# Score operands of an attention layer kept octet by octet: K spread in 32-byte runs, Q in 2 KB rows

## The diff under test

K's and Q's turned rows are copied to SBUF in another order of tokens, so that the two tokens that stay side by side in a run are the inner index. K's spread then writes 64 runs of 16 elements per row where it wrote 8 runs of 128, so that an octet of K is 128 contiguous elements. Q's spread writes one row of 1024 elements per partition, and the matmul reads an octet of Q as 8 runs of 16 elements. Before, both were read with a step of 8 elements. The constant `order`, with which the transposes permute the tokens, is made by one instruction in place of two, and two waits count one less.

```diff
@@ -244,8 +244,8 @@
             def spread_k(s, i):
 
                 sp.wait_ge(rows_out, 8 * s + 2 * i + 1)
-                src = rows[:, 0].rearrange("p (x n) -> p x n", x=8)
-                dst = KT[:, i % 2].rearrange("p (x a n) -> p a x n", x=8, a=2)
+                src = rows[:, 0].rearrange("p (z n) -> p z n", z=P // 2)
+                dst = KT[:, i % 2].rearrange("p (z a n) -> p a z n", z=P // 2, a=2)
                 for a in range(2):
                     for row in (0, 2 * D):
                         sp.dma_start(dst[row:row + 2 * D, a], src[2 * D * a:2 * D * (a + 1)]).then_inc(kT_in[i % 2], 16)
@@ -253,8 +253,8 @@
             def spread_q(s, i):
 
                 sp.wait_ge(rows_out, 8 * s + 2 * i + 2)
-                src = rows[:, 1].rearrange("p (x n) -> p x n", x=8)
-                dst = QT[:, i % 2].rearrange("p (x a n) -> p a x n", x=8, a=2)
+                src = rows[:, 1]
+                dst = QT[:, i % 2].rearrange("p (a n) -> p a n", a=2)
                 for a in range(2):
                     at = 2 * D * a
                     sp.dma_start(dst[0:2 * D, a], src[at:at + 2 * D]).then_inc(qT_in[i % 2], 16)
@@ -365,9 +365,10 @@
                     pe.wait_ge(qT_in[i % 2], 192 * s + 96 * (i // 2) + 96)
                 wait_if_any(pe, af_ready, 16 * s + n)
 
-                k_oct, q_oct = (t[:, i % 2].rearrange("p (i c l) -> p i l c", i=2, l=8)[:, j // 2] for t in (KT, QT))
+                k_oct = KT[:, i % 2].rearrange("p (n c) -> p n c", n=OCT)
+                q_oct = QT[:, i % 2].rearrange("p (a n q c) -> p n q a c", a=2, n=OCT, q=4)
                 for m in range(4):
-                    last = pe.matmul(sc[:, m], k_oct[:, 4 * (j % 2) + m], q_oct[:, 4 * (j % 2) + m], start=True, stop=True)
+                    last = pe.matmul(sc[:, m], k_oct[:, 4 * j + m], q_oct[:, 4 * j + m], start=True, stop=True)
                 last.then_inc(sc_done, 1)
 
             def weigh(s, i, j):
@@ -459,7 +460,7 @@
                         if more and (i, g) in turned:
                             turn_x(s + 1, turned[i, g])
 
-            pe.wait_ge(consts_made, 7)
+            pe.wait_ge(consts_made, 6)
             for i in range(TILES):
                 turn_x(0, i, first=True)
             pe.wait_ge(xT_ready, TILES)
@@ -482,7 +483,7 @@
         def _(dve):
             def own_token():
 
-                dve.wait_ge(consts_made, 7)
+                dve.wait_ge(consts_made, 6)
                 dve.tensor_reduce(parity[:], ident32[:].rearrange("p (a u) -> p u a", u=2), AX.X,
                                   ALU.add).then_inc(blocks_ready, 1)
                 dve.wait_ge(blocks_ready, 1)
@@ -869,8 +870,8 @@
 
                 tiles = 2 * s + (i - 1) // 2 + 1
                 wait_if_any(act, (kT_in, qT_in)[j][(i - 1) % 2], (64, 96)[j] * tiles)
-                act.copy(rows[:, j].rearrange("p (x m t) -> p x m t", x=8, m=PAIRED),
-                         tp[j][:].rearrange("p (m x t) -> p x m t", x=8, m=PAIRED)).then_inc(rows_out, 1)
+                act.copy(rows[:, j].rearrange("p (z m u) -> p z m u", u=2, m=PAIRED),
+                         tp[j][:].rearrange("p (m z u) -> p z m u", u=2, m=PAIRED)).then_inc(rows_out, 1)
 
             def gelu(s, f):
                 p = f // 2
@@ -1027,11 +1028,10 @@
                                    pattern=[[-1, P]], channel_multiplier=1).then_inc(consts_made, 1)
                 pool.affine_select(out=minus_ident[:], in_=minus_ident[:], compare_op=ALU.is_equal, fill=0.0, base=0,
                                    pattern=[[-1, P]], channel_multiplier=1).then_inc(consts_made, 1)
-                for i in range(2):
-                    o3 = order[:, 64 * i:64 * i + 64].rearrange("p (q u l) -> p q u l", q=4, u=2)
-                    pool.affine_select(out=o3, in_=o3, compare_op=ALU.is_equal, fill=0.0, base=-16 * i,
-                                       pattern=[[-32, 4], [-1, 2], [-2, 8]],
-                                       channel_multiplier=1).then_inc(consts_made, 1)
+                o3 = order[:].rearrange("p (n q u) -> p n q u", q=4, u=2)
+                pool.affine_select(out=o3, in_=o3, compare_op=ALU.is_equal, fill=0.0, base=0,
+                                   pattern=[[-2, 16], [-32, 4], [-1, 2]],
+                                   channel_multiplier=1).then_inc(consts_made, 1)
                 b3 = blocks[:].rearrange("p (a b) -> p a b", b=32)
 
                 pool.affine_select(out=b3, in_=b3, compare_op=ALU.is_ge, fill=0.0, base=0,
```

## The program it belongs to

```python
# x: (8, 1024, 512) f32; W_qkv (512, 1536), b_qkv (1536,), w_up (2048, 512), w_down (512, 2048)
xn = layernorm(x)
qkv = (xn @ W_qkv + b_qkv).reshape(B, N, 3, 16, 32)
q, k, v = qkv[:, :, 0] * 32 ** -0.5, softmax(qkv[:, :, 1], -1), qkv[:, :, 2]
attn = einsum('bnhd,bngd->bnhg', q, k)          # 16 x 16 head scores for each token by itself
att = einsum('bnhg,bngd->bnhd', attn, v)
def ternary_linear(x, w):
    w_t = sign(w) * (abs(w) > 0.5 * mean(abs(w)))
    return (x / (rms(x) + 1e-8)) @ w_t.T
ffn = ternary_linear(gelu(ternary_linear(xn, w_up)), w_down)
return x + att.reshape(B, N, C) + ffn
```

## Baseline

| | before |
|---|---|
| median of three runs | 1847.95 us (1847.91 to 1848.36) |
| profiled execution, span | 1846.1 us |
| TensorE matmul busy | 1800.1 us, 98% |
| VectorE, ScalarE, GpSimd busy | 1413.6, 1088.4, 997.5 us |
| granted TensorE clock | 9 tenths or more in all slices |
| TensorE in the chain of work that ended last | 94%, of it the scores 13% |
| score matmuls (L370) | 1024, mean 410 ns each |
| transposes of K and Q (L357) | 1024, mean 220 ns each |
| eviction of a turned tile (L872, ScalarE) | 128, mean 1005 ns |
| DMA packets, of them under 512 B | 293630, 274016 |
| VectorE, ScalarE busy from 986 to 1006 us, a scoring phase | 15.68 us, 14.27 us |

### Its profile

One profiled execution on the slowest core, in us unless ns is written; L12 is line 12 of the kernel. 1 busy time (PEld: TensorE's weight loads), 2 busy tenths in 40 slices (PEclk: granted clock), 3 DMA queues, 4 the chain that ended last, 5 costly groups with the idle time before them and its releaser, 6 DMA issues.

```text
span 1846.1 us, 32768 instructions
## 1 busy us (share of the span) xinstructions
PE 1800.1 (98%) x11328; PEld 947.7 (51%) x11328; DVE 1413.6 (77%) x2018; ACT 1088.4 (59%) x1520; POOL 997.5 (54%) x868
## 2 busy tenths in 40 slices
PE   1999999999999999999999999999999999999999
PEld 0555454555545555454555545555454554545554
DVE  7787786868868687786868878687786868868675
ACT  4774656647465574755647465574655746566573
POOL 2165573745737365573645737456473654737455
PEclk9999999999999999999999999999999999999999
DMA  7021221303122131222203122131221313122021
GB/s 290 17 76 47 69 58 57 68 23 80 50 66 57 30 80 45 68 51 58 68 27 80 51 63 57 33 81 45 68 51 41 77 35 79 46 68 57 24 67 47
DMA packets 293630, 113.43 MB, mean 61 GB/s; under 512 B 274016, under 2 KB 274016, under 8 KB 293088
## 3 DMA queue, kind: packets, MB, share of 16 engines
q1 hardware_dynamic: 293600, 113.04, 22.9%
HBM read 29.10 MB, written 16.78 MB: 25 GB/s over the span
## 4 chain that ended last, share of the span: by engine, by line
PE 94%; DVE 3%; issue 2%; ACT 1%; DMA 0%; POOL 0%; DVEq 0%; ACTq 0%; POOLq 0%
PE proj L328 26%; PE ud L398 24%; PE ud L345 23%; PE sc L370 13%; PE ov L381 3%; PE tp L357 3%; PE tp L315 2%; DVE region L671 0%; PE ud L408 0%; DVE region L680 0%; PE tp L302 0%; DVE region L618 0%; DMA x_next<-in_L_attn_x_dram 0%; ACT region L879 0%; ACT wdT L843 0%
## 5 line engine op out<-in xcount | busy, mean ns | idle before, releaser
L328 PE MATMUL proj<-wq,xT 128*128 128x512 f16 x2304 | 531.7, 380 | 20.5 <-issue 20.5
L398 PE MATMUL ud<-wdT,region 128*128 128x512 f16 x2048 | 501.1, 380 | 0.0
L345 PE MATMUL ud<-xT,wuT 128*128 128x512 f16 x2048 | 480.0, 379 | 2.0 <-ACT region L879 2.0
L1089 POOL TENSOR_TENSOR region<-region 128x512 f16<-128x512 f32 x256 | 325.6, 1277 | 122.7 <-ACT region L916 122.1
L328 PEld LDWEIGHTS proj<-wq,xT 128*128 128x128 f16 x2304 | 225.8, 99 | 288.6 <-issue 23.5
L345 PEld LDWEIGHTS ud<-xT,wuT 128*128 128x128 f16 x2048 | 198.1, 99 | 219.2 <-ACT region L879 3.8
L916 ACT CAST region<-region 128x512 f16<-128x512 f32 x256 | 159.2, 622 | 248.2 <-DVE region L660 248.2
L398 PEld LDWEIGHTS ud<-wdT,region 128*128 128x128 f16 x2048 | 192.0, 100 | 186.0
L370 PE MATMUL sc<-region 128*128 128x128 f16 x1024 | 281.6, 410 | 2.3 <-DVE region L660 2.1
L1100 POOL TENSOR_TENSOR region<-region 128x512 f32<-128x512 f32 x112 | 143.0, 1276 | 234.5 <-DVE region L680 234.5
L671 DVE TENSOR_SCALAR region<-region 128x1024 f16<-128x1024 f32 x128 | 134.8, 1053 | 167.7 <-ACT region L879 167.7
(11 more groups left out here) (127 smaller groups left out, 2114.1 us busy)
## 6 DMA issues: line engine op xcount, KB each, us to landing
region<-region SPq DMA_DIRECT2D x384, 128.0 KB, 2.9
x_next<-in_L_attn_x_dram SPq DMA_DIRECT2D x16, 1024.0 KB, 5.3
region<-region SPq DMA_DIRECT2D x256, 64.0 KB, 2.3
out_dram<-region SPq DMA_DIRECT2D x64, 256.0 KB, 2.0
region<-in_L_ffn_w_up_dram SPq DMA_DIRECT2D x4, 1024.0 KB, 15.4
region<-in_L_ffn_w_down_dram SPq DMA_DIRECT2D x4, 1024.0 KB, 15.0
region<-in_L_attn_W_qkv_dram SPq DMA_DIRECT2D x4, 768.0 KB, 8.4
bias<-in_L_attn_b_qkv_dram SPq DMA_DIRECT2D x1, 768.0 KB, 11.7
```

The lines of the kernel that those rows point to most:

```text
L328: last = pe.matmul(proj[n % 2][:], xT[:, part, c, i * P:(i + 1) * P], wq16[:, wpart, c, col * C:(col + 1) * C], start=(k == 0), stop=(k == ...
L345: last = pe.matmul(ud[f % 2][:], wuT[:, c, f * P:(f + 1) * P], xT[:, part, c, :], start=(c == 0 and part == 0), stop=(c == CC - 1 and part ...
L398: last = pe.matmul(ud[i % 2][:], hT[:, part, f, i * P:(i + 1) * P], wdT[:, f, :], start=(f == 0 and part == 0), stop=(f == FC - 1 and part ...
L1089: pool.tensor_tensor(a_lo[:, 4 * j:4 * j + 4].rearrange("p a b -> p (a b)"), af[:, j % 2], a_hi[:, 4 * j:4 * j + 4].rearrange("p a b -> p ...
```

## Timing with the edit

The edit cost 2.9% of the run time.

| | before | after |
|---|---|---|
| median | 1847.93 us | 1901.47 us (1900.2 to 1902.68) |
| ratio to before | | 1.0291, 95% interval 1.0276 to 1.0305 |
| profiled execution, span | 1846.1 us | 1899.8 us |
| TensorE matmul busy | 1800.1 us | 1669.5 us |
| mean granted TensorE clock | 1.000 | 0.978 |

What follows compares the result with a forecast made beforehand. TensorE was taken to bound the kernel, holding 94% of the chain that ended last. Shorter scores (177 us off) gave about 1672 us, plus 56 us for K's spread, 1728; predicted 1725 us, range 1675 to 1960.

Steps and rivals of the forecast that it cites:

- scores without the step of 16 bytes: Score matmuls on TensorE: run like the transposes, 0.69 us less per piece, times 256 pieces, 177 us off, about 1672 us.
- K's spread: Added cost of K's 32-byte packets: 3.5 us lost before tile 3's scores in each of 16 groups, 56 us.
- the way to a slower kernel that the forecast told: Mostly fixed packet cost: K's spread 20 us a tile, some 30 us lost per group, about 2150 us; slower given 0.34.
- The time of K's spread: DMA queue, per tile: 2.7 us if cost goes by bytes, 20 us if all fixed; the middle, 10 us, was taken.
- The wait that follows: Tile 3's first scores, behind 10 us for K and 4 for Q, start near 930: 3.5 us lost per group.
- VectorE should stay just under TensorE: Scoring phases: VectorE works 78% and ScalarE 71%, and both should stay just under TensorE; no time added.

## Looking back

### Why the prediction was wrong

The forecast was 1725 us and faster; the kernel took 1901.5 us, slower by 2.9%. The forecast took off 177 us (scores without the step of 16 bytes), which gives about 1672 us, added 56 us (K's spread), and put VectorE's part at nothing. **The main cause of the outcome is that two costs took back more than the 177 us: waits of the faster scores behind VectorE's work, 134 us, and K's spread in runs of 32 bytes, 95 us.** 1672 + 134 + 95 = 1901 us. Of the 176 us between forecast and measurement 134 are the first, which wasn't in the sum, and 39 the second, 95 instead of 56 (the forecast's own sum was 1728). The time lies inside the range that was given, 1675 to 1960 us, by luck: the way to a slower kernel that the forecast told was a costlier spread, not VectorE.

**K's spread in runs of 32 bytes turned the remaining gain into a loss.** With that spread written in long rows and all else as after the change (K's elements are then of other tokens), the kernel took 1806.5 us, 95 us less, and was faster than before; with the spread put alone into the kernel before, it took 1924.6 us, 77 us more. The bytes are the same; the cost comes from one place: the first scores of tile 3, in the down-projections, stand close behind that tile's transposes. After the change 16 waits, one per group, of 5.0 us each stand there, 80.2 us in all:

```profile
PE sc L371 <- issue: 80.2, 16, 5.3
```

**The gain on the score matmuls was forecast rightly.** A piece of four score matmuls went from 0.93 us to 0.22 us from its start to the next (0.24 forecast, where its transposes of 58 ns give 0.23). The Trainium skill, Advanced Engine Details and Errata, section SBUF Cachelines, says that reads which take a new 16-byte line at every access are slower; this trace agrees, since a step of 16 bytes on both operands took 232 ns a matmul and contiguous K with 32-byte runs of Q about 55 ns.

**The time of K's spread came out near the forecast, by luck.** The forecast took 10 us for K's spread of a tile, halfway between a cost by bytes (2.7 us) and a fixed cost per packet (20 us); no row spoke for the middle. The issue of K's four DMAs took 8.4 us and the first of Q's was held 2.5 us behind them, 10.9 us; in the spread 54 GB/s at a share of 0.74 over 16 engines is 32 / 54 x 16 x 0.74 = 7.0 ns of an engine for a packet, where one of 256 bytes took about 20 ns. The Trainium skill, DMA: Bandwidth & Descriptors, section Why small descriptors are slow (HBM only), says that transfers from SBUF to SBUF do not suffer from small descriptors; here they do, 54 GB/s against 183, and the measurement decides.

**The wait that follows was sized too small.** The forecast put 3.5 us in front of tile 3's scores; it was 5.0 us. In one group after the change K's spread began 3.7 us after the first of K's transposes (937.00 to 940.69), where 1.9 us were reckoned and the kernel before had 2.5 (914.13 to 916.60): ScalarE, after a wait of 1.64 us for VectorE, came to the copy only at 939.7. From K's first issue to the scores it took 15.6 us, where 14 were reckoned: 10.9 us until Q's first DMA was let go, and 4.7 us for Q's six, which are issued one by one. TensorE was ready 14.4 us after those transposes, not 12.4, because it had itself waited 1.8 us for masks: 3.7 + 15.6 - 14.4 = 4.9 us.

**The clock was left out of the sum.** In each of the 16 waits of 5 us, or just behind it, the granted clock fell to 0.50, the level of 1.2 GHz, stayed there for 3.4 us in seven groups and for 6.8 us in the other nine, and was then 1.00 again. The down-projections behind the wait average 394 ns instead of 379. With K's spread in long rows TensorE's busy time is 27.9 us less (1641.6 against 1669.5), and the mean clock 0.999 instead of 0.978. The Trainium skill, TensorE: Matmul & The Clock Gate, Part 1, says that the array has these two levels and is set to the lower one after idleness; the trace agrees. So the spread costs 80.2 + 27.9 - 12.9 = 95.2 us, where 12.9 us is what the waits for masks shrank behind these waits (96.9 instead of 109.8 us). This fits the 95 us between the two kernels.

**The step that failed worst was "VectorE should stay just under TensorE".** The forecast read it from busy shares, VectorE 78% of a scoring phase before, and gave it no term in the sum. VectorE does its work in a fixed order, and a score piece may only start when the mask of the piece before has read the one buffer. As long as four scores took 0.93 us, the mask came in time (one wait of 2.1 us in the whole kernel); with 0.22 us TensorE comes early and waits. Even without the long waits the kernel took 1806.5 us, 134 us above the 1672 us that the shorter scores would give by themselves, and 109.8 us of waits for the mask stood in front of the scores. The timeline of VectorE after the change, in one phase (start, time, instruction):

```profile
1025.03 0.73 DVE L672 TENSOR_SCALAR region<-region 128x1024 f16<-128x1024 f32 x1 [1.63 <-ACT region L880]
1025.80 2.07 DVE L674 SCALAR_TENSOR_TENSOR region<-region 128x1024 f16<-128x1024 f32 x1
1027.79 0.68 DVE L661 TENSOR_TENSOR region<-sc,blocks 128x512 f32<-128x512 f32 x1
```

```profile
1025.06 0.39 PE L371 MATMUL sc<-region 128*128 128x128 f16 x4
1025.28 1.89 PE L345 MATMUL ud<-xT,wuT 128*128 128x512 f16 x8
1028.53 0.40 PE L371 MATMUL sc<-region 128*128 128x128 f16 x4 [1.36 <-DVE region L661]
```

The scores of 1025.06 were ready at about 1025.4, but VectorE first split a pair of hidden blocks into two f16 parts and got to the mask at 1027.8; the next scores waited 1.36 us for it. In that phase, 1012 to 1032, VectorE was busy for 16.58 of 20 us, and it stood idle for 1.63 us just before the split, until ScalarE was done; so it had time to spare, but not at the masks. With that split cut to a quarter, masks whole and K's spread in long rows, the waits fell to 27.6 us and the kernel took 1713.2 us, 93 us less than with the whole split. With the mask cut to a quarter instead, the waits stayed at 82.5 us and the kernel took 1774.7 us. That VectorE's work ahead of the masks holds them up is shown; that another order of the same work would free them is not, since the first cut took 165 us off VectorE's busy time and the second 84 us, and no run changed the order.

The way to a slower kernel that the forecast told, a spread of 20 us a tile and 2150 us, is not what happened; the spread held the queue for 10.9 us.

Of the 134 us, 109.8 are waits for masks and 7.9 waits for the copy of the weighed sums, with K's spread in long rows. The rest doesn't show as idle time: TensorE's busy time fell by 158.5 us (1800.1 to 1641.6), not by 177. A score piece is recorded as 0.40 us long but takes 0.22 us to the next, so a part of each wait may be counted as busy; that reading is argued, not tested. With the split cut to a quarter, 27.6 us of waits for masks and 7.9 us for the copy remained.

Three things stay open. The lighter split was not run together with the spread in 32-byte runs; by the sum, 1672 + 95 = 1767 us, that would be faster than before, so the slowdown may need both costs. Which of the two strided operands made the old scores slow was not separated: both changed together, and K kept as it was with only Q in runs, which would need no 32-byte packets, was not run. A later place for tile 3's scores, which might hide the spread as it is, wasn't tried either.

### What to carry to other kernels

A faster producer on the bottleneck engine reaches its consumer earlier: before counting the gain, walk the consumer's fixed order of work and see when its next piece can be done, rather than read its busy share. When a transfer is made slower to make a read faster, price it at the place with the least distance between producer and consumer, with everything that is issued behind it in the same queue, and add the half clock if TensorE will stand idle for some microseconds there.

### What had not been expected of the hardware

The strided scores do not get slower with the clock. In the kernel before with the new spread alone, the first piece of tile 3 in one group ran at a granted clock of 0.50 from start to end and took 0.92 us, as much as the 0.93 us at full clock:

```profile
387.40 1.10 PE L370 MATMUL sc<-region 128*128 128x128 f16 x4 [3.17 <-issue]
388.32 1.89 PE L398 MATMUL ud<-wdT,region 128*128 128x512 f16 x4
387.40:388.32 0.92, 0.92 (x4) 0.60 (x5) 0.00 (x0) 0.00 (x0) 0.00 (x0) 0.50 0.00 0
```

After the change a piece with contiguous K took 0.38 us (956.33 to 956.71) at 0.50 and 0.22 at full clock. So the read, not the array's clock, set the pace of the strided matmuls.

With the new spread alone, 15 of its 16 waits of 3.1 to 3.7 us in front of tile 3's scores had the half clock at their end or behind them, and one of 3.15 us had not. With K's spread in long rows the clock stayed at 1.00 behind the waits for masks of up to 1.5 us, and fell to 0.50 at the end of the only longer one, of 2.84 us in the first group.

On VectorE, the second instruction of the split took one of two times. For 256 elements it was 0.43 us in 60 cases, none with an elementwise instruction of GpSimd beside it, and 1.26 us in 60, all with one, as the two cases below. For 1024 elements it was about 1.23 and 2.06 us, 64 cases each and again 0.83 us apart: all the long ones had such an instruction beside them, but so had 16 of the short ones. So the mean fell only to half (845 ns instead of 1644), not to a quarter. Whether GpSimd is the cause was not tested.

```profile
923.00 0.43 DVE L675 SCALAR_TENSOR_TENSOR region<-region 128x256 f16<-128x256 f32 x1
933.41 1.26 DVE L675 SCALAR_TENSOR_TENSOR region<-region 128x256 f16<-128x256 f32 x1
933.18 1.21 POOL L1075 TENSOR_TENSOR region<-region 128x512 f16<-128x512 f32 x1
```
